# A new table for the order planner, and products that nobody reads at planned waits of TensorE

## The chip, the cores and the metric

The kernel runs on one core of a Trainium2 chip. The metric is the device time of one execution in microseconds (us), lower is better. The profiled execution of the kernel before has a span of 915.3 us.

## The reference, cut to what matters

A two-layer "perceiver" over 64 batches of 32 queries of width 128, with 257 context rows a batch, all in float32. Each layer has cross attention to the context (16 heads of depth 8), causal self attention among the 32 queries (layer 0 adds a bias from products of "lines"), and a feed-forward part in which every token goes to 2 of 8 experts:

```python
x = x + L0_xattn(layernorm(x), ctx, ctx, mask)    # scores doubled where mask is 1, -1e9 where it is 0
x = x + L0_attn(layernorm(x))                     # causal; logits + plucker bias
x = x + L0_ffn(layernorm(x))                      # gate, up, down of 2 of 8 experts
x = x + L1_xattn(layernorm(x), ctx, ctx)
x = x + L1_attn(layernorm(x))
x = x + L1_ffn(layernorm(x))                      # 2 of 8 experts, hidden width 512
```

## The kernel before, in words

Four batches (128 tokens) are a **job**; there are 16 groups of four and 2 layers, so jobs 0 to 31, of which 0 to 15 are layer 0. Three jobs are under way at a time, each in its own set of buffers (job number modulo 3, the number behind a buffer's name: `P0`, `spread1`). A job's work is cut into **steps** with a kind and a number: `kproj` and `vproj` (keys and values of the context), `ln` and `lnT` (layer norm on DVE and POOL, then a transpose on TensorE), `qproj`, `bq` (POOL spreads the queries over heads), `scores`, `soft` (DVE maximum, ACT exponential), `ptrans` (TensorE transposes the weights), `pv`, `norm`, `oproj`, then the self attention: `qk`, `kself`, `vself`, `lines`, `linesN` (a power on POOL, L1022), `linesU`, `linesT` (TensorE transposes the lines, L1185), `jlines`, `sscore` (TensorE L1201, then DVE L1473 and L1477, then POOL subtracts the maximum at L1051, then ACT L1324), `sptrans`, `spv` (TensorE L1211 and L1214), `route`. The jobs of a part are then sorted by expert into tiles of 128 tokens: `sort`, `scat` (POOL writes rows), `xload`, `wload` (an expert's weights), `tT`, `tup`, `tdown`, `ystore`, `gath` (POOL gathers, L1070), `mix`, `xstore`.

For jobs 3 to 15 the mask is made into a bias by a trip through memory with three staging buffers (in `hT`): `mload` (SP, L895), `mask` (POOL L957, then DVE L1378 and L1380), `mstore` (SP, L899), `maskin` (SP, L855). The `mload` of job n waits until the `mstore` of job n-3 has landed, the `mask` of job n waits for its `mload`.

Each engine, and the SP queue that issues the DMAs, runs its steps strictly in an order that is found when the kernel is built. `list_schedule` is a planner: it takes the durations in `step_parts`, a lag after each producer in `AFTER` (2.3 us behind an SP step, `SCATTERED` = 2.9 us behind a gather), the eight PSUM banks, and a priority for each step, and picks step by step. The priorities come from `BONUS` (by kind, layer and engine), `WHEN` (by job), `WHEN_PART`, `LAG_TILE` and `LAG`; `STICK`, `EAGER` and `REACH` weigh them. Those numbers were found by a search outside the kernel. What the planner gives is three tables: the order on each engine, the bank of each step, the place of each block of transposed weights. A step waits on semaphores for its operands in any case, so an order that differs from the plan's times costs waits only.

In a TensorE step the wait for its bank (`wait_empty`) comes first, then the wait for the operand. With four-way tiling (`TILED`: `scores`, `pv`, `vself`, `spv`) the array is used in 32-row or 32-column strips.

Of the kernel before, what the change touches and what calls it, by code (L numbers as in the profile page):

```python
# [103 lines left out]
SWITCH = 0.1  # L104
OF_PARTS = ("sort", "wload", "xload", "tT", "tup", "tdown", "ystore")
# [51 lines left out]
BEGIN = 4.0  # L157
# [317 lines left out]

def build_order():
# [27 lines left out]
BONUS = {("bo", 0, PE): 129848, ("bo", 0, DVE): 330318, ("bq", 0, POOL): 251510, ("bq", 1, POOL): 734737, ("ctx", 0,
         SP): 649010, ("ctx", 1, SP): -25006, ("gates", 1, DVE): -306123, ("gath", 0, POOL): -568621, ("gath", 1,
         POOL): 227541, ("jlines", 0, PE): 688400, ("jlines", 0, VACT): 56194, ("jlines", 0, POOL): 18229, ("kproj",
         0, PE): -85338, ("kproj", 0, VACT): -815304, ("kproj", 1, PE): -304763, ("kproj", 1, VACT): -412110,
         ("kself", 0, VACT): 384635, ("kself", 0, POOL): 125974, ("kself", 1, VACT): 452006, ("kself", 1, POOL):
         25075, ("ktail", 0, POOL): -493297, ("ktail", 1, POOL): -361727, ("lines", 0, PE): 534138, ("lines", 0,
         VACT): 168192, ("lines", 0, POOL): -49497, ("linesN", 0, DVE): -736766, ("linesN", 0, POOL): -81730,  # L510
         ("linesT", 0, PE): 233222, ("linesT", 0, VACT): 924778, ("linesT", 0, POOL): 50757, ("linesU", 0, DVE):
         34808, ("ln", 0, DVE): 422564, ("ln", 0, POOL): 117936, ("ln", 1, DVE): -22294, ("ln", 1, POOL): -93489,
         ("lnT", 0, PE): 100221, ("lnT", 0, VACT): 842051, ("lnT", 0, POOL): 226730, ("lnT", 1, PE): 387146, ("lnT",
         1, VACT): 67610, ("lnT", 1, POOL): -109974, ("mask", 0, DVE): 512120, ("mask", 0, POOL): -28273, ("maskin",
         0, SP): -43563, ("mix", 0, DVE): 141391, ("mix", 1, DVE): -499181, ("mload", 0, SP): 33598, ("mstore", 0,
         SP): -984821, ("norm", 0, DVE): 45285, ("norm", 1, DVE): -127572, ("oproj", 0, PE): 312072, ("oproj", 0,
         DVE): -480134, ("oproj", 1, PE): 356796, ("oproj", 1, DVE): 74442, ("ptrans", 0, PE): -1512, ("ptrans", 0,
         VACT): -331285, ("ptrans", 1, PE): 282838, ("ptrans", 1, VACT): -58415, ("pv", 0, PE): -74234, ("pv", 1, PE):
         -108524, ("qk", 0, PE): 73455, ("qk", 0, VACT): 530394, ("qk", 0, POOL): 970407, ("qk", 1, PE): 283379,
         ("qk", 1, VACT): 83124, ("qk", 1, POOL): 731677, ("qproj", 0, PE): 191605, ("qproj", 0, VACT): -12588,  # L520
         ("qproj", 1, PE): -127619, ("qproj", 1, VACT): 50052, ("route", 0, PE): 74535, ("route", 0, DVE): -13751,
         ("route", 0, VACT): -93191, ("route", 1, PE): 248148, ("route", 1, DVE): 391325, ("route", 1, VACT): 883527,
# [18 lines left out]
        -147314, -228919, 116349, -421386, 811398, 98610, 169698, 19154, -35215, 303319, 17886, 9466, 8888, 159182,  # L541
        441185, 219362, -363624, -378762]
WHEN_PART = [-41732, 7242, -38200, 37657, -80454, 390813]
LAG_TILE = [594, -1853, 9912, 8335, 3412, -14349]

# [1157 lines left out]
```

## Time and profile before

| what | value |
|---|---|
| median of 3 runs | 915.6 us (910.61 to 915.81) |
| the profiled execution's own time | 917.1 us |
| its span | 915.3 us |
| its granted clock, mean | 0.968 |
| TensorE busy | 800.1 us (87%) |
| POOL, DVE, ACT busy | 605.1, 639.1, 611.0 us |
| chain that ended last | PE 41%, DVE 18%, POOL 16%, issue 10%, ACT 8%, DMA 6% |

### The profile page before, as it was taken

What the parts mean: (1) busy time and instruction counts of PE and PEld (TensorE: products, weight loads), DVE (VectorE), ACT (ScalarE), POOL (GpSimd) and SP (SyncE); (2) the same over time, 40 slices, a digit from 0 to 9 for tenths busy, and PEclk for the clock granted to TensorE, in tenths of its full rate; (3) what the DMA queues carried; (4) which work ended last, traced back from release to release, by engine and by line L of the source; (5) the groups of instructions that cost most, each with busy time, mean ns of one, the idle gap of its engine ahead of it and who ended that gap; (6) DMA issues with size and microseconds to landing.
All of it is one profiled execution on the core that took longest, in us unless ns stands there. A gap on an engine that the chain in (4) does not pass through costs nothing.

```text
span 915.3 us, 27761 instructions
## 1 busy us (share of the span) xinstructions
PE 800.1 (87%) x9592; PEld 628.2 (69%) x9592; DVE 639.1 (70%) x2233; ACT 611.0 (67%) x1995; POOL 605.1 (66%) x837
## 2 busy tenths in 40 slices
PE   6894888799887899998898999988898999998997
PEld 4663566567556777776665787766566787877886
DVE  2763666676786598786586686888776787636776
ACT  4991677688677477766679557876687777644321
POOL 6477967867788866677978661478587654336432
PEclk9997999999899999999989999999899999999999
DMA  8853111021241355133104275112151344777886
GB/s 229 259 134 111 47 54 48 29 68 25 69 148 51 104 151 138 56 101 87 46 14 154 73 210 151 56 53 88 31 172 41 96 133 134 217 223 244 243 276 212
DMA packets 73240, 109.33 MB, mean 119 GB/s; under 512 B 9232, under 2 KB 53392, under 8 KB 72976
## 3 DMA queue, kind: packets, MB, share of 16 engines
q1 hardware_dynamic: 69264, 99.68, 36.5%
q0 software_dynamic: 3840, 7.87, 2.8%
q8 instruction: 80, 1.31, 0.6%
q14 instruction: 56, 0.46, 0.2%
HBM read 92.04 MB, written 15.48 MB: 117 GB/s over the span
## 4 chain that ended last, share of the span: by engine, by line
PE 41%; DVE 18%; POOL 16%; issue 10%; ACT 8%; DMA 6%; SPq 0%; POOLq 0%; DVEq 0%; ACTq 0%
PE bank L1246 6%; PE bank L1141 6%; PE bank L1254 5%; PE bank L1134 4%; POOL rows L1060 4%; PE bank L1201 4%; DMA yb<-made,row 3%; PE bank L1154 3%; DVE P L1408 3%; PE bank L1103 3%; PE bank L1110 2%; ACT P L1289 2%; DVE heads L1431 2%; ACT PT L1300 2%; POOL rstd L964 2%
## 5 line engine op out<-in xcount | busy, mean ns | idle before, releaser
L1141 PE MATMUL bank<-cst,P 128*128 128x128 f32 x1024 | 155.5, 283 | 10.6 <-ACT P L1292 5.5
L1300 ACT COPY PT<-bank 128x512 f32<-128x512 f32 x256 | 148.6, 594 | 21.6 <-PE bank L1141 20.0
L1141 PEld LDWEIGHTS bank<-cst,P 128*128 128x128 f32 x1024 | 114.9, 143 | 49.0 <-issue 29.4
L1289 ACT ACTIVATE P<-P,nmax 128x257 f32<-128x257 f32 x256 | 131.2, 515 | 20.5 <-DVE nmax L1408 20.3
L1292 ACT ACTIVATE P<-bank,nmax 128x257 f32<-128x257 f32 x256 | 123.8, 492 | 26.5 <-DVE nmax L1412 26.0
L1408 DVE CUSTOM_DVE_ANT_0 P<-bank,maskb 128x257 f32<-128x257 f32 x256 | 112.3, 476 | 17.0 <-PE bank L1134 16.9
L1412 DVE TENSOR_REDUCE nmax<-bank 128x1 f32<-128x257 f32 x256 | 96.0, 413 | 24.9 <-PE bank L1134 24.6
L1134 PE MATMUL bank<-KT,spread 32*128 32x257 f32 x1024 | 93.9, 436 | 15.2 <-ACT PT L1300 5.1
L1254 PE MATMUL bank<-blob,hT 128*128 128x128 f32 x648 | 91.7, 283 | 7.9 <-DVE hT L1579 4.1
L1246 PE MATMUL bank<-xgT,blob 128*128 128x128 f32 x704 | 92.8, 278 | 1.7 <-DVE nmax L1408 0.5
L1070 POOL DMA_INDIRECT yb<-made,row x60 | 59.6, 993 | 51.4 <-DMA made<-yt 24.6
L1254 PEld LDWEIGHTS bank<-blob,hT 128*128 128x128 f32 x648 | 80.4, 194 | 14.8 <-issue 8.5
L1246 PEld LDWEIGHTS bank<-xgT,blob 128*128 128x128 f32 x704 | 85.0, 193 | 5.8 <-issue 3.4
L998 POOL TENSOR_TENSOR spread<-qs,cst 128x512 f32<-128x512 f32 x64 | 66.6, 1042 | 31.2 <-ACT qs L1283 19.3
L1154 PE MATMUL bank<-PT,V 128*32 128x128 f32 x2048 | 72.8, 284 | 5.2 <-ACT PT L1300 4.5
L1060 POOL DMA_INDIRECT rows<-xnall,row x60 | 60.3, 1004 | 25.2 <-issue 16.2
L1103 PE MATMUL bank<-ctxT,wsq 128*128 128x512 f32 x128 | 68.5, 634 | 3.2 <-DMA ctxT<-ctx_in 3.0
L1134 PEld LDWEIGHTS bank<-KT,spread 32*128 32x128 f32 x1024 | 42.9, 188 | 39.7 <-issue 23.8
L1110 PE MATMUL bank<-wsq,ctxT 128*128 128x128 f32 x512 | 69.4, 285 | 0.3 <-ACT hT L1344 0.3
L1154 PEld LDWEIGHTS bank<-PT,V 128*32 128x32 f32 x2048 | 55.0, 113 | 20.1 <-ACT PT L1300 10.2
L1110 PEld LDWEIGHTS bank<-wsq,ctxT 128*128 128x128 f32 x512 | 63.8, 198 | 5.5 <-issue 5.0
L990 POOL TENSOR_TENSOR xpb<-xall,bo 128x128 f32<-128x128 f32 x64 | 29.0, 455 | 54.8 <-DVE xall L1455 51.0
(150 smaller groups left out, 1812.8 us busy)
## 6 DMA issues: line engine op xcount, KB each, us to landing
blob<-blob_in SPq DMA_DIRECT2D x58, 578.0 KB, 4.7
blob<-blob_in SPq DMA_DIRECT2D x46, 384.0 KB, 3.7
ctxT<-ctx_in SPq DMA_DIRECT2D x32, 512.0 KB, 3.7
maskb<-bias SPq DMA_DIRECT2D x52, 129.0 KB, 2.8
xg<-rows SPq DMA_DIRECT2D x88, 64.0 KB, 2.7
made<-yt SPq DMA_DIRECT2D x88, 64.0 KB
bias<-hT SPq DMA_DIRECT2D x13, 129.0 KB, 2.9
hT<-mask_in SPq DMA_DIRECT2D x13, 128.5 KB, 2.2
```

What stands on the lines that cost most here:

```text
L1060: pool.indirect_dma_start(out=rows_d[p % 2], out_offset=bass.IndirectOffsetOnAxis(ap=row[p][:, k:k + 1], axis=0), in_=xnall[:, g, :], in_o ...
L1110: ins = nc.tensor.matmul(ps[:, k * 128:k * 128 + 128], ctxT[s][:, a:a + 128], w(f"v{l}"), start=True, stop=True)
L1134: nc.tensor.matmul(bank[bank_of[step, g]][:, 0:SK], BQ[s][rows, m, :, :], KT[s][rows, m, :], start=True, stop=True, tile_position=(32 * g, ...
L1141: ins = nc.tensor.transpose(ps[:, k * 128:k * 128 + 128], P[s][:, 2 * m + k // 2, (k % 2) * 128:(k % 2) * 128 + 128], ident)
L1154: ins = nc.tensor.matmul(ps[32 * g:32 * g + 32, 128 * b:128 * b + 128], V[s][:, 2 * b + k, 32 * g:32 * g + 32], PTH[:, place_of[n, b][0], ...
L1246: ins = nc.tensor.matmul(ps[:, k * 128:k * 128 + 128], blob[q % NW][:, k * 128:k * 128 + 128], tokens, start=True, stop=True)
L1254: ins = nc.tensor.matmul(ps[:, 0:128], hT[:, q % NH, k * 128:k * 128 + 128], blob[q % NW][:, 512 + 128 * k:640 + 128 * k], start=(k == 0), ...
L1289: nc.scalar.activation(P[s][:, m, :], P[s][:, m, :], ACT.Exp, bias=nmax[s][:, m:m + 1], scale=-1.0, accum_out=sums[s][:, m:m + 1]).then_in ...
L1292: nc.scalar.activation(P[s][:, m, :], ps[:, 0:SK], ACT.Exp, bias=nmax[s][:, m:m + 1], accum_out=sums[s][:, m:m + 1]).then_inc(exp_done[s], 1)
L1300: nc.scalar.copy(PT[:, where, m % 2 * 512:m % 2 * 512 + 512], ps[:, :]).then_inc(pt_done[s], 1)
L1408: nc.vector.tensor_tensor_reduce(P[s][:, m, :], ps[:, 0:SK], mbias[s][:, b, :], mscale[s][:, b:b + 1], LOWEST, ALU.add, ALU.min, nmax[s][: ...
L1412: nc.vector.tensor_reduce(nmax[s][:, m:m + 1], ps[:, 0:SK], X, ALU.max, negate=True).then_inc(max_done[s], 1)
```

## The change

Two things. All numbers of the planner's table are replaced; the planner, its durations and its lags are as before, so the same 4852 steps come out in another order. And a new function `idle_before` goes through the plan: where TensorE, with the step's bank free, would sit idle for more than 0.4 us before a step that is not tiled, it notes 0.9 of that time divided by 0.227 us. As many products of the 128x128 identity with itself are then issued in front of the step's operand wait, into the bank that the step overwrites.

```diff
+IDLE, FILLED = 0.4, 0.9
...
+def idle_before(names, by_start, start, slots, occ, nbank, frees, frees_k):
+
+    warm, free, bank_free = {}, BEGIN, [BEGIN] * 8
+    for x in by_start:
+        kind, n, m, e = names[x]
+        if e == PE:
+            t = max([free] + [bank_free[slots[x][k]] for k in range(nbank[x])])
+            if nbank[x] and kind not in TILED and start[x] - t > IDLE:
+                warm[kind, n, m] = int((start[x] - t) * FILLED / MM)
+            free = start[x] + occ[x]
+        if frees[x] >= 0:
+            for k in range(nbank[frees[x]]):
+                if frees_k[x] in (-1, k):
+                    bank_free[slots[frees[x]][k]] = start[x] + occ[x] + 0.1
+    return warm
...
+    warm = idle_before(names, by_start, start, slots, occ, nbank, frees, frees_k)
...
-STICK = 2.2546
-EAGER, REACH, LAG = 0.0446394, 0.0699, 84.67
+STICK = 1.3707
+EAGER, REACH, LAG = 0.0002527, 0.0413, -1165.03
...
-WHEN_PART = [-41732, 7242, -38200, 37657, -80454, 390813]
+WHEN_PART = [-56001, -52110, 365, 10526, 75115, 338127]
...
+                for _ in range(warm.get(step, 0) if have_constants else 0):
+                    nc.tensor.matmul(ps[:, 0:128], ident, ident, start=True, stop=True)
```

The new table of counts has 36 entries with 94 products; the first entry (three, before `tails`) stands ahead of the constants and is not issued, so 91 products are, at 35 places (40 of them at 16 `ptrans` steps). Of these 75 lie in front of steps 7 to 355 of TensorE's 1279, in the first third of the program.

**Place 1: POOL around the self softmax of job 0.** Before, with buffer numbers; L957 on `hT` is a `mask` step, L1051 is the subtraction for job 0.

```order
L957 TENSOR_SCALAR hT<-hT 128x257
L990 TENSOR_TENSOR xpb1<-xall,bo 128x128
L962 TENSOR_TENSOR veps1<-mv1,cst 128x1
L964 TENSOR_TENSOR rstd1<-veps1,cst 128x1
L977 COPY KT2<-ktail 128x4
L971 TENSOR_SCALAR xn1<-xall,mv1,rstd1 128x128
L957 TENSOR_SCALAR hT<-hT 128x257
L1051 TENSOR_TENSOR P0<-P0,nmax0 128x512
L957 TENSOR_SCALAR hT<-hT 128x257
```

And now (L976 is the `mask` step, L1070 the subtraction):

```order
L1009 TENSOR_TENSOR xpb1<-xall,bo 128x128
L981 TENSOR_TENSOR veps1<-mv1,cst 128x1
L983 TENSOR_TENSOR rstd1<-veps1,cst 128x1
L976 TENSOR_SCALAR hT<-hT 128x257
L990 TENSOR_SCALAR xn1<-xall,mv1,rstd1 128x128
L976 TENSOR_SCALAR hT<-hT 128x257
L1070 TENSOR_TENSOR P0<-P0,nmax0 128x512
L996 COPY KT2<-ktail 128x4
L1026 TENSOR_TENSOR heads2<-heads2,vtail 128x128
L1017 TENSOR_TENSOR spread1<-qs1,cst 128x512
```

Before, seven `mask` steps (jobs 3 to 9) stand ahead of the subtraction of job 0, the last directly ahead of it; now five do (jobs 3 to 7). The masks of jobs 8 to 12 moved behind it, and follow each other with little between them:

```order
L976 TENSOR_SCALAR hT<-hT 128x257
L1009 TENSOR_TENSOR xpb2<-xall,bo 128x128
L981 TENSOR_TENSOR veps0<-mv0,cst 128x1
L983 TENSOR_TENSOR rstd0<-veps0,cst 128x1
L976 TENSOR_SCALAR hT<-hT 128x257
L990 TENSOR_SCALAR xn0<-xall,mv0,rstd0 128x128
L1070 TENSOR_TENSOR P1<-P1,nmax1 128x512
L976 TENSOR_SCALAR hT<-hT 128x257
L1017 TENSOR_TENSOR spread0<-qs0,cst 128x512
L976 TENSOR_SCALAR hT<-hT 128x257
```

These are `mask` 8, 9, 10 and 11, with the second layer norm's `xpb` of job 2, layer norm and query spread of job 3, and the subtraction of job 1 between them.

**The SP queue at the same place.** Before (L855 `maskin`, L899 `mstore`, L895 `mload`, L841 a context load):

```order
L841 DMA ctxT<-ctx_in 128x1024
L855 DMA maskb<-bias 32x4x258 x4
L899 DMA bias<-hT 128x258
L895 DMA hT<-mask_in 128x257
L899 DMA bias<-hT 128x258
L895 DMA hT<-mask_in 128x257
```

And now (L860 the context load, L918 `mstore`, L914 `mload`, L874 `maskin`):

```order
L860 DMA ctxT<-ctx_in 128x1024
L918 DMA bias<-hT 128x258
L914 DMA hT<-mask_in 128x257
L918 DMA bias<-hT 128x258
L914 DMA hT<-mask_in 128x257
L874 DMA maskb<-bias 32x4x258 x4
L918 DMA bias<-hT 128x258
L914 DMA hT<-mask_in 128x257
```

Before, the load for `mask` 9 is the last of the rows shown, behind the store of job 7, the load of job 10 and the store of job 6. Now it is the second load shown, right behind the store of job 6; and the context load of job 7, which before came after the store of job 5 and the load of job 8, is now ahead of both.

**Place 2: TensorE at the self attention of job 1.** Before: the transpose of the lines, the last layer norm of job 0, `jlines`, `route`, `sscore` of job 1 (eight rows, of which the first two are shown), then job 3's first layer norm.

```order
L1162 MATMUL bank<-wsq,heads 128x128
L1185 MATMUL bank<-cst,lp 128x128
L1120 MATMUL bank<-cst,xnall 128x128
L1190 MATMUL bank<-P,jscaled 128x128
L1219 MATMUL bank<-wsq,xnT 128x8
L1201 MATMUL bank<-P,spread 128x128
L1201 MATMUL bank<-P 128x128
...
L1120 MATMUL bank<-cst,xn 128x128
L1123 MATMUL bank<-xnT,wsq 128x128
```

And now:

```order
L1183 MATMUL bank<-wsq,heads 128x128
L1115 MATMUL bank<-cst 128x128 x3
L1206 MATMUL bank<-cst,lp 128x128
L1141 MATMUL bank<-cst,xnall 128x128
L1211 MATMUL bank<-P,jscaled 128x128
L1240 MATMUL bank<-wsq,xnT 128x8
L1115 MATMUL bank<-cst 128x128 x6
L1222 MATMUL bank<-P,spread 128x128
L1222 MATMUL bank<-P 128x128
...
L1115 MATMUL bank<-cst 128x128 x9
L1141 MATMUL bank<-cst,xn 128x128
L1115 MATMUL bank<-cst 128x128 x2
L1144 MATMUL bank<-xnT,wsq 128x128
```

The steps stand in the same order; 3, 6, 9 and 2 identity products (L1115) are new in front of four of them, each group ahead of the wait for the operand.

## Rows read from the trace of the kernel before

**Rows 1.** The page, part 1: busy us, share, instructions.

```profile
PE 800.1 (87%) x9592; PEld 628.2 (69%) x9592; DVE 639.1 (70%) x2233; ACT 611.0 (67%) x1995; POOL 605.1 (66%) x837
```

**Rows 2.** Windows of the span: length, busy time of each engine, granted clock, DMA.

```profile
core 0: us, PE busy (x) PEld busy (x) DVE busy (x) ACT busy (x) POOL busy (x), PEclk, DMA share, GB/s
62.00:125.00 63.00, 41.82 (x538) 31.95 (x536) 33.48 (x123) 30.43 (x92) 46.03 (x63) 0.89 0.30 87
125.00:300.00 175.00, 148.16 (x1874) 108.33 (x1875) 121.00 (x479) 132.70 (x425) 138.80 (x191) 0.97 0.21 62
...
800.00:915.30 115.30, 99.92 (x1021) 91.32 (x1020) 70.91 (x235) 41.37 (x147) 49.11 (x58) 0.98 0.78 240
```

**Rows 3.** Timeline of TensorE, 62 to 92 us: start, us, row, idle before.

```profile
68.97 1.08 PE L1154 MATMUL bank<-PT,V 128*32 128x128 f32 x32
...
77.54 0.66 PE L1211 MATMUL bank<-P,VB 128*32 128x32 f32 x32 [7.49 <-issue]
...
88.27 0.30 PE L1185 MATMUL bank<-cst,lp 128*128 128x128 f32 x1 [4.70 <-DVE lp L1467]
```

**Rows 4.** Timeline of POOL and DVE in that stretch.

```profile
57.35 1.09 POOL L957 TENSOR_SCALAR hT<-hT 128x257 f32<-128x257 int32 x1
...
64.72 0.69 DVE L1477 TENSOR_REDUCE nmax<-P 128x16 f32<-128x512 f32 x1
...
73.91 1.10 POOL L957 TENSOR_SCALAR hT<-hT 128x257 f32<-128x257 int32 x1 [8.32 <-DMA hT<-mask_in]
74.98 1.05 POOL L1051 TENSOR_TENSOR P<-P,nmax 128x512 f32<-128x512 f32 x1
...
84.85 2.91 POOL L1022 TENSOR_TENSOR lrn<-lss,cst 128x16 f32<-128x16 f32 x1
```

**Rows 5.** Timeline of the SP queue in that stretch.

```profile
68.36 0.35 SPq L895 DMA_DIRECT2D hT<-mask_in  x1
68.76 0.43 SPq L899 DMA_DIRECT2D bias<-hT  x1
71.85 0.33 SPq L895 DMA_DIRECT2D hT<-mask_in  x1
```

**Rows 6.** Windows exactly at stretches of half clock: the first two, then the sum over the five before 311 us.

```profile
75.17:82.00 6.83, 4.46 (x80) 4.00 (x81) 4.28 (x11) 2.17 (x6) 6.67 (x10) 0.50 0.54 154
88.82:95.65 6.83, 5.37 (x22) 4.69 (x22) 2.43 (x10) 1.05 (x5) 6.37 (x10) 0.50 0.07 20
...
sum 27.31, PE 22.77 PEld 19.25 DVE 11.58 ACT 5.08 POOL 23.55; mean PE 4.55 PEld 3.85 DVE 2.32 ACT 1.02 POOL 4.71
```

**Rows 7.** The same view with the seven later stretches too (12 in all): the sum.

```profile
sum 58.04, PE 52.30 PEld 41.88 DVE 28.46 ACT 24.08 POOL 43.97; mean PE 4.36 PEld 3.49 DVE 2.37 ACT 2.01 POOL 3.66
```

**Rows 8.** Chain that ended last: start, us, what; sixteen records are eight products.

```profile
91.35 3.75 PE bank L1201 x16
...
559.96 1.79 PE bank L1246 x16
```

**Rows 9.** Timeline of TensorE: the other long waits at untiled steps.

```profile
91.35 0.77 PE L1201 MATMUL bank<-P,spread 128*128 128x128 f32 x2 [1.13 <-POOL P L1040]
...
168.13 0.30 PE L1120 MATMUL bank<-cst,xn 128*128 128x128 f32 x1 [1.72 <-POOL xn L971]
...
231.52 0.46 PE L1162 MATMUL bank<-wsq,heads 128*128 128x128 f32 x2 [1.17 <-DVE heads L1451]
...
435.33 0.30 PE L1120 MATMUL bank<-cst,xnall 128*128 128x128 f32 x1 [1.70 <-POOL xnall L971]
```

**Rows 10.** Waits of TensorE over the whole span: us in total, times, longest us.

```profile
PE bank L1141 <- ACT P L1292: 5.5, 7, 1.7
...
PE bank L1141 <- ACT P L1289: 3.4, 7, 0.9
```

**Rows 11.** Timeline of TensorE and SP at the end.

```profile
904.80 2.05 PE L1254 MATMUL bank<-blob,hT 128*128 128x128 f32 x8 [2.32 <-DVE hT L1579]
...
901.00 12.67 SPq L929 DMA_DIRECT2D out<-xall  x13
```

More of the change, by code:

```diff
@@ L498, in build_order @@
             held[places[x]] = (j, m // 2)
-    return orders, banks, place_of
-STICK = 2.2546
-EAGER, REACH, LAG = 0.0446394, 0.0699, 84.67
[L504 to L522, printed above, removed]
-         ("scat", 0, POOL): 83840, ("scat", 1, POOL): -255534, ("scores", 0, PE): 53821, ("scores", 1, PE): 316881,
-         ("sel", 0, DVE): 202549, ("sel", 0, POOL): -435666, ("sel", 1, DVE): 535326, ("sel", 1, POOL): -37030,
-         ("soft", 0, DVE): -21057, ("soft", 0, VACT): -82661, ("soft", 1, DVE): 348791, ("soft", 1, VACT): 269910,
-         ("sort", 0, PE): 244998, ("sort", 0, DVE): 974971, ("sort", 1, PE): 541580, ("sort", 1, DVE): 213420,
-         ("sptrans", 0, DVE): 145510, ("sptrans", 1, DVE): -723303, ("spv", 0, PE): 676836, ("spv", 1, PE): 39832,
-         ("sscore", 0, PE): 24681, ("sscore", 0, DVE): 476848, ("sscore", 0, VACT): 174592, ("sscore", 0, POOL):
-         -90939, ("sscore", 1, PE): 134441, ("sscore", 1, DVE): -256467, ("sscore", 1, VACT): 367161, ("sscore", 1,
-         POOL): 432369, ("tT", 0, PE): -176910, ("tT", 0, VACT): -135381, ("tT", 1, PE): -474180, ("tT", 1, VACT):
-         67042, ("tails", 0, PE): 307233, ("tails", 0, DVE): -380686, ("tails", 1, PE): 428476, ("tails", 1, DVE):
-         -102626, ("tdown", 0, PE): -77185, ("tdown", 0, DVE): -86514, ("tdown", 1, PE): 61936, ("tdown", 1, DVE):
-         300499, ("tup", 0, PE): -122667, ("tup", 0, DVE): -159725, ("tup", 0, VACT): -47072, ("tup", 1, PE): -138814,
-         ("tup", 1, DVE): 372011, ("tup", 1, VACT): -688728, ("vproj", 0, PE): 14491, ("vproj", 0, VACT): -927301,
-         ("vproj", 1, PE): -460303, ("vproj", 1, VACT): -800468, ("vself", 0, PE): 138090, ("vself", 0, VACT):
-         -121547, ("vself", 0, POOL): 57482, ("vself", 1, PE): 151898, ("vself", 1, VACT): 198287, ("vself", 1, POOL):
-         -29981, ("wload", 0, SP): -153446, ("wload", 1, SP): -55710, ("xload", 0, SP): -621447, ("xload", 1, SP):
-         -28663, ("xpb", 0, POOL): 235169, ("xpb", 1, POOL): -463641, ("xstore", 1, SP): -610750, ("ystore", 0, SP):
-         -97667, ("ystore", 1, SP): 334107, ("zero", 0, SP): 521442}
@@ L549 @@
+WHEN = [810570, 436586, -216605, -130601, -88512, 95458, -10400, 133018, 169636, 69149, 103297, 100188, -54272,
+        121634, -97445, -252846, 80370, -373124, 759648, 29454, 307840, -92524, -227443, 181875, 4634, 159256,
+        -125819, 148992, 501972, 40132, -316798, -335008]
+WHEN_PART = [-56001, -52110, 365, 10526, 75115, 338127]
+LAG_TILE = [3155, -255, 8195, 6684, -244, -19028]
 WCOL = {}
@@ L562, in perceiver @@
 def perceiver(nc, x_d, ctx_d, tail_d, mask_d, wsq_d, blob0_d, blob1_d, const_d, bcol_d, brow_d, rows_d, made_d, bias_d, out_d):
[L563 removed]
+    orders, bank_of, place_of, warm = build_order()
     bank_fills = [[] for _ in range(8)]
```

42 lines of the change are left out of this document (37 added, 5 removed).

## The prediction

> **What bounds the kernel now.** I read the busy times first. TensorE is busy 87% of the span, the next engine 70% [rows 1], and the work on it is the same before and after, so the time can fall only by TensorE's idle time (915.3 - 800.1 = 115.2 us) and by what it runs at half clock. Then the windows: where is that idle time? In 62 to 125 us TensorE is idle 21.2 of 63 us; in 125 to 300 us 26.8 of 175; in the last 115 us 15.4 [rows 2]. So the densest idle time is at 62 to 125 us, at jobs 0 to 3 of layer 0. The timeline there shows two holes: 7.49 us ahead of `spv` of job 0 and 4.70 us ahead of `linesT` of job 1 [rows 3]. The profile puts the first down to "issue", that is, it sees no releaser. The other engines' rows show it: DVE had the maximum of job 0 ready at 65.4, but POOL subtracted it only at 74.98, since it stood idle 8.32 us in a `mask` step ahead, waiting for that mask's load [rows 4]. That load was issued at 71.85, behind the load of job 10 (68.36) and the store of job 6 (68.76), which had to land [rows 5]. One late load on POOL's queue thus stopped every engine. Last, the clock: it was 0.50 in 12 stretches of 58.04 us together, with 52.30 us of TensorE work in them [rows 7]; the first begins 5 us after TensorE had gone idle at 70.05 [rows 3, 6].
>
> **The change part by part.** The sum goes against the profiled execution's own 917.1 us, which is 1.5 us above the median of the runs shown.
>
> *The mask load.* `mask` 8 and 9 are now behind the subtraction of job 0, the load of job 9 is ahead of the load of job 10 on SP, and the last of the five masks that stay ahead had run by 58.4 us before [rows 4]. So the 7.49 us go: **-7.5**. Bounds: 0 (another wait takes exactly its place) and -8.3 (POOL's whole wait). I take TensorE's own, since it is the engine that ends the time. With it goes the reason for the first half-clock stretch: 4.46 us of TensorE work ran there [rows 6], of which half is excess: **-2.2** (bounds 0 and -2.2).
>
> *`linesT` of job 1.* Before, from the subtraction's start to this transpose took 88.27 - 74.98 = 13.3 us [rows 3, 4]. The chain is POOL's: spreads, lines, the power of 2.91 us. Two `mask` steps of 1.10 us leave that stretch, so its operand comes 11.1 us after the subtraction. TensorE begins `spv` 2.6 us after the subtraction (77.54 - 74.98) and now has some 7.2 us of work up to `linesT`: `spv`, three `ptrans`, four `vproj` of 0.9 us each, a `pv` of 1.08, two `oproj`. It comes there after 9.8 us and waits 1.3 in place of 4.70: **-3.4** (bounds 0 and -4.7).
>
> *What is late next.* Two new waits. Ahead of job 3's first `lnT` nine products stand; before there was no wait worth a row, as TensorE was itself late. On POOL two masks, an `xpb` and a layer norm now come before it. Nine products are 9 x 0.224 = 2.0 us, and I take that as the wait. Then masks 8 to 12 come close together on POOL. A staging buffer's round is the store's issue, its landing, the next load (68.76 to 73.91, 5.15 us [rows 4, 5]) and 1.10 us of POOL with some 0.8 us of DVE and handing over: 7.1 us. POOL's work between `mask` 9 and `mask` 12 (two more masks, the subtraction of 1.05, a spread, two layer norms' parts) is about 7 us, so each of the later ones may wait 0 to 3 us; behind them wait the layer norms of jobs 1 and 2. I take 1.5. Together **+3.5**; bounds 0 and +8.3, the stall over again.
>
> *The products.* Sixteen records, eight products, of 128x128 take 1.79 us at full clock [rows 8], so 0.224 us each, and 3.75 us at half clock. 91 products are 20.4 us of TensorE. How much lies in idle time? The counts come from planned waits, so I held plan against trace: the same rule on the order before would put 6 products before `sscore` of job 1 (1.34 us; the trace has 1.13), 6 before `lnT` 1 of job 5 (1.34; 1.72), 5 before `oproj` of job 8 (1.12; 1.17), 4 before `lnT` 2 of job 14 (0.90; 1.70) [rows 9], and 22 at `linesT` (4.93; 4.70) [rows 3]. At large waits the plan is good. At the small ones it is less so: the `ptrans` steps get 40 products, 9.0 us, while all waits of `ptrans` for ACT in the whole run were 8.9 us [rows 10]. I take a fifth of the 20.4 us as not covered: **+4.0**, bounds 0 and +20.4. The cover is the wait for the operand; where the operand is early or the bank late, the products stand in the open.
>
> *The rest of the order.* The rule would put 127 products on the order before and puts 94 on this one. 13 of the 33 fewer are around job 1's self attention, counted above; 20 x 0.224 = 4.5 us of planned waits are gone elsewhere. The plan does not know a stall like the first, so I take **-3.0**; bounds -9 (twice that) and +4.7 (one more hole like that at `linesT`).
>
> *The clock.* In the first third 22.77 us of work ran at half clock [rows 6], 11.4 us of excess, of which 2.2 are counted. The products keep TensorE at work in planned holes of up to 2 us, but most idle time there is in waits too short for the rule or tiled. I take **-2.5**; bounds 0 and -9.2. After 315 us there are few products and nothing changes. The Trainium skill (TensorE: Matmul & The Clock Gate, Part 1, The HAM clock gate) says that the ramp penalty is under 1% of a typical kernel's span; by that the whole kernel could win back at most 9.2 us, and this term would be about -1, the sum 907.5. The rows speak for more here: half of 52.30 is 26.2 us, 2.9% of the span.
>
> *The end.* `mix` of job 28 still stands ahead of the `tup` on DVE for which TensorE waits 2.32 us [rows 11], so that stays. All 16 output stores now follow the last weight load, where 13 did, which took 12.67 us with the waits [rows 11]. The three more cost SP 3 x 0.43 us, hidden as the last store waits for the last sum; at most +1.3 without that cover. I take 0.
>
> Sum: 917.1 - 7.5 - 2.2 - 3.4 + 3.5 + 4.0 - 3.0 - 2.5 = **906.0 us**.
>
> **The rivals.**
> A. *The gain is given back by POOL.* POOL is busy 46.0 of 63 us in that stretch, more than TensorE [rows 2], and the masks only moved. SP has the context load of job 7 ahead of the store of job 5 now: until job 4's values are out, all mask traffic behind it stands. If the mask waits cost the upper bound 8.3 in place of 3.5 and nothing comes from the rest (0 for -3.0), the time is 906.0 + 4.8 + 3.0 = 914. Against it: two masks fewer ahead of the subtraction. Chance 0.20.
> B. *Slower: the products stand in the open.* Their place is `ptrans`, `qproj` and `lnT`, where the bank wait comes first and a late bank leaves the products behind the operand. All 20.4 us open is 16.4 more than taken: 922.4; with the clock term at 0, 925. It decides as soon as 13 us more than I take are open (against the mark of 924.8), or if the masks cost 8.3 as well, from 8 us on. Against it: the agreement at five large waits. Chance 0.11.
> C. *The clock stays full and the order is good.* The products take TensorE through all holes of the first third: 6.7 us more (-9.2 for -2.5), and half of the other excess of the order term, 2 us: 897. In its favour, the first fall stands behind the idle stretch from 70.05 us. The Trainium skill (same page and part) says that the throttled state is the default and activity releases it; by that rule the products would do just this. Chance 0.18.
> D. *The change does not do what it says.* The table only shuffles steps of equal worth, and the stall comes back at another late load: 915 to 917. Chance 0.05.
> The forecast has 0.46.
>
> **How the numbers follow.** 1% of 915.6 is 9.2 us, about what a measurement of this kernel can tell from no change; the marks are 906.4 and 924.8. The forecast's own range is 901 to 912, and a little over half of it (0.28 of 0.46) lies below 906.4. Faster: 0.28 + 0.18 (C) = 0.46. Same: 0.18 + 0.20 (A) + 0.05 (D) = 0.43. Slower: 0.11 (B). For 8 in 10 the range takes in A, most of C and the milder half of B: 895 to 920.
>
> **What would show it.** Right: in the profile after, POOL's longest wait for a mask load is under 3 us, `spv` of job 0 has no idle time ahead, `linesT` of job 1 runs by 80 us, TensorE's idle time in 62 to 125 us is under 14 us with the products counted as busy, and half clock in the first third is under 20 us. Wrong: a POOL wait of 5 us or more in masks 8 to 15; TensorE waits for operands in the first third that vanish less than the products add (its busy time there grows by 17 us in any case, 75 x 0.224, so the stretch up to step 355 must not be longer than before); new holes after 315 us, where I assume none.

## The result, and the profile after

The change takes the kernel from 915.7 us (median, 910.61 to 917.29) to **885.4 us** (882.98 to 888.43). The ratio is 0.9672, with a 95% interval of 0.9623 to 0.972. The forecast was 906.0 us, the range 895 to 920. So the sign was right, and the time lies 9.6 us below the range. The profiled execution took 882.98 us, its span is 881.2 us and its mean granted clock 0.992 (0.968 before).

The page of the kernel after, part 1, beside [rows 1]:

```profile
PE 799.9 (91%) x9774; PEld 635.9 (72%) x9774; DVE 638.7 (72%) x2233; ACT 608.5 (69%) x1995; POOL 605.9 (69%) x837
```

TensorE has 182 records more (91 products, two records each), and yet its busy time is 799.9 us against 800.1. The products use about 20 us, and about 20 us that other work took longer at half clock are gone. The other engines are as before. Windows, beside [rows 2]:

```profile
core 0: us, PE busy (x) PEld busy (x) DVE busy (x) ACT busy (x) POOL busy (x), PEclk, DMA share, GB/s
62.00:125.00 63.00, 55.06 (x720) 41.79 (x719) 42.63 (x159) 42.21 (x128) 54.10 (x72) 1.00 0.35 103
125.00:300.00 175.00, 156.69 (x1948) 118.24 (x1947) 121.46 (x472) 126.64 (x407) 142.20 (x198) 0.98 0.23 67
765.90:881.20 115.30, 101.08 (x1065) 92.45 (x1064) 74.29 (x247) 49.27 (x173) 52.04 (x61) 1.00 0.76 237
```

TensorE is idle 7.9 us in 62 to 125 us, where it was 21.2 us, and its clock is full there, where it was 0.89. POOL does 8 us more in that stretch, and its waits for mask loads there shrank. Waits of POOL from 40 to 125 us, before and then after (us in total, times, longest):

```profile
POOL hT L957 <- DMA hT<-mask_in: 10.7, 3, 8.3
```

```profile
POOL hT L976 <- DMA hT<-mask_in: 1.2, 3, 0.7
```

POOL's timeline from 56 to 76 us, L976 the `mask` step and L1070 the subtraction of job 0, beside [rows 4]:

```profile
59.02 1.09 POOL L976 TENSOR_SCALAR hT<-hT 128x257 f32<-128x257 int32 x1
61.25 1.10 POOL L976 TENSOR_SCALAR hT<-hT 128x257 f32<-128x257 int32 x1 [0.34 <-DMA hT<-mask_in]
62.31 1.05 POOL L1070 TENSOR_TENSOR P<-P,nmax 128x512 f32<-128x512 f32 x1
```

The subtraction now runs at 62.31 us, 12.7 us earlier. The load that POOL waits for at 61.25 us (that of `mask` 7) was issued 2.2 us before; the context load (L860) and a store come behind it. The SP queue, beside [rows 5]:

```profile
56.18 0.34 SPq L918 DMA_DIRECT2D bias<-hT  x1
59.02 0.35 SPq L914 DMA_DIRECT2D hT<-mask_in  x1
59.47 1.80 SPq L874 DMA_DIRECT2D maskb<-bias  x4
61.37 0.38 SPq L860 DMA_DIRECT2D ctxT<-ctx_in  x1
```

And the clock, beside [rows 6, 7]: windows at the stretches of half clock. There are two, and a rest of 0.1 us at the end, in the whole span, 13.7 us with 11.75 us of TensorE work, where it was 58.04 us with 52.30.

```profile
268.50:275.30 6.80, 5.19 (x29) 3.87 (x30) 4.40 (x19) 2.11 (x9) 5.14 (x4) 0.50 0.26 91
463.10:469.90 6.80, 6.56 (x36) 5.13 (x36) 2.97 (x11) 4.96 (x18) 5.95 (x8) 0.50 0.77 282
sum 13.70, PE 11.75 PEld 9.00 DVE 7.37 ACT 7.07 POOL 11.09; mean PE 3.92 PEld 3.00 DVE 2.46 ACT 2.36 POOL 3.70
```

At the first of the two, TensorE stands before a `scores` step (L1155, tiled, so the rule puts no product there). The wait came with the new order (a_noprod has it too, before none of `scores` behind "issue" was over 0.5 us):

```profile
269.48 1.24 PE L1155 MATMUL bank<-KT,spread 32*128 32x257 f32 x8 [2.69 <-issue]
```

Milestones say where the gain arises. They are the times at which TensorE starts a step in the profiled executions:

| start of | before | new order, no products | after | lead of after |
|---|---|---|---|---|
| `route` of job 0 | 89.7 | 75.0 | 75.3 | 14.4 |
| `route` of job 1 | 108.5 | 95.9 | 92.0 | 16.5 |
| first `sort` | 252.1 | 238.5 | 234.7 | 17.4 |
| second `sort` | 474.8 | 455.0 | 453.1 | 21.7 |
| fourth `sort` | 789.2 | 768.6 | 758.9 | 30.3 |
| end of its work | 912.6 | 892.9 | 878.2 | 34.4 |

Half of the lead of `after` is there at 235 us. The other half comes later, where the forecast had nothing. The order without products is 13.6 us ahead at the first `sort` and 19.7 us at the end.

### The profile page after: what moved, and what is told of

The parts are those of the page before. It is cut to its first block, busy times and chain, and to the rows that moved or that the text cites. A ratio compares the mean times of both kernels' runs of the same rounds, so it can differ in the third digit from the quotient of the medians.

```text
span 881.2 us, 28093 instructions
## 1 busy us (share of the span) xinstructions
PE 799.9 (91%) x9774; PEld 635.9 (72%) x9774; DVE 638.7 (72%) x2233; ACT 608.5 (69%) x1995; POOL 605.9 (69%) x837
## 4 chain that ended last, share of the span: by engine, by line
PE 46%; DVE 17%; POOL 15%; issue 9%; ACT 6%; DMA 5%; SPq 1%; POOLq 0%; DVEq 0%; ACTq 0%
PE bank L1267 7%; PE bank L1162 6%; PE bank L1275 6%; PE bank L1155 5%; POOL rows L1079 4%; PE bank L1222 4%; PE bank L1175 3%; PE bank L1131 3%; PE bank L1124 2%; DVE heads L1452 2%; DMA yb<-made,row 2%; DVE P L1429 2%; ACT P L1310 1%; ACT PT L1321 1%; PE bank L1183 1%
## 5 line engine op out<-in xcount | busy, mean ns | idle before, releaser
L1321 ACT COPY PT<-bank 128x512 f32<-128x512 f32 x256 | 150.4, 597 | 16.4 <-PE bank L1162 14.2
L1162 PE MATMUL bank<-cst,P 128*128 128x128 f32 x1024 | 153.4, 280 | 4.1 <-ACT P L1313 1.2
L1310 ACT ACTIVATE P<-P,nmax 128x257 f32<-128x257 f32 x256 | 131.6, 518 | 22.4 <-DVE nmax L1429 21.7
L1162 PEld LDWEIGHTS bank<-cst,P 128*128 128x128 f32 x1024 | 115.4, 143 | 37.0 <-issue 19.5
L1155 PE MATMUL bank<-KT,spread 32*128 32x257 f32 x1024 | 93.1, 433 | 21.5 <-DVE nmax L1429 3.4
L1433 DVE TENSOR_REDUCE nmax<-bank 128x1 f32<-128x257 f32 x256 | 95.6, 413 | 17.6 <-PE bank L1155 17.4
L1275 PE MATMUL bank<-blob,hT 128*128 128x128 f32 x648 | 89.5, 280 | 4.8 <-DVE hT L1600 4.1
L1089 POOL DMA_INDIRECT yb<-made,row x60 | 59.4, 990 | 37.7 <-DMA made<-yt 13.3
L1155 PEld LDWEIGHTS bank<-KT,spread 32*128 32x128 f32 x1024 | 42.4, 186 | 46.8 <-issue 29.1
L1175 PE MATMUL bank<-PT,V 128*32 128x128 f32 x2048 | 69.0, 275 | 5.1 <-ACT PT L1321 4.8
L1175 PEld LDWEIGHTS bank<-PT,V 128*32 128x32 f32 x2048 | 52.4, 109 | 18.4 <-ACT PT L1321 10.9
```

The costliest lines, as they stand in the source:

```text
L1155: nc.tensor.matmul(bank[bank_of[step, g]][:, 0:SK], BQ[s][rows, m, :, :], KT[s][rows, m, :], start=True, stop=True, tile_position=(32 * g, ...
L1162: ins = nc.tensor.transpose(ps[:, k * 128:k * 128 + 128], P[s][:, 2 * m + k // 2, (k % 2) * 128:(k % 2) * 128 + 128], ident)
L1175: ins = nc.tensor.matmul(ps[32 * g:32 * g + 32, 128 * b:128 * b + 128], V[s][:, 2 * b + k, 32 * g:32 * g + 32], PTH[:, place_of[n, b][0], ...
L1275: ins = nc.tensor.matmul(ps[:, 0:128], hT[:, q % NH, k * 128:k * 128 + 128], blob[q % NW][:, 512 + 128 * k:640 + 128 * k], start=(k == 0), ...
L1310: nc.scalar.activation(P[s][:, m, :], P[s][:, m, :], ACT.Exp, bias=nmax[s][:, m:m + 1], scale=-1.0, accum_out=sums[s][:, m:m + 1]).then_in ...
L1321: nc.scalar.copy(PT[:, where, m % 2 * 512:m % 2 * 512 + 512], ps[:, :]).then_inc(pt_done[s], 1)
```

## The experiments

Two theories stood at first. **By the order:** the gain is the new table's, and the products pay for little. **By the clock:** the products keep TensorE's clock up and give much of it. Experiments on the kernel before and the kernel after separate the two, then each is cut into parts. Ratios are to the kernel before on the same chip, with 95% intervals.

### The new order without products, and products on the old order

a_noprod: `after` with no product issued.

```diff
-                for _ in range(warm.get(step, 0) if have_constants else 0):
+                for _ in range(0):
```

> The new order without any identity product. Theory 1 (the products buy the clock): the granted clock falls back from 0.99 to about 0.97, some 60 us of half clock come back with about 20 us of excess, of which the order's own gain of 13 us (idle time without products: 101.7 against 115.2 us) is kept: 898 to 905 us. Theory 2 (the new order itself has so few long holes that the clock stays up): clock 0.98 or more and 883 to 890 us. Theory 3 (the products cost about what they bring): 883 to 890 with the clock down.

Measured: 895.5 us (892.44 to 897.36), ratio 0.9741 [0.9712, 0.977], clock 0.969 to 0.977.

b_oldprod: `after` with the table of before, so the old order and the 124 products that the rule puts on it.

```diff
-STICK = 1.3707
+STICK = 2.2546
...
```

> The order before with the products that the rule puts on it: 124 at 44 places. Theory 1: the clock rises from 0.968 to about 0.985 and the time falls by 10 to 18 us, to 898 to 906. Theory 2: 124 products are 28 us of TensorE, nearly all inside waits; little changes, 912 to 920, and the clock stays near 0.97.

Measured: 909.9 us, ratio 0.9907 [0.9882, 0.9932], clock 0.985 to 0.987.

The order alone wins 22 us (895.5 against 917.6 for the kernel before, measured beside it). In the two profiled executions 14 of the 19.7 us between the spans are idle time of TensorE that went (115.2 to 101.1 us); the other 5.6 are busy time, as less of its work ran at half clock. The products win 10.1 us more by the medians (885.4 against 895.5), 6.3 by the two ratios; on the old order 7.7 by the medians and 8.5 by the ratio. Both theories hold, and both terms had been taken too small. What a product does is seen at job 1's `sscore` (L1222). TensorE's timeline in a_noprod:

```profile
74.96 0.29 PE L1240 MATMUL bank<-wsq,xnT 128*128 128x8 f32 x2
76.78 0.77 PE L1222 MATMUL bank<-P,spread 128*128 128x128 f32 x2 [1.53 <-POOL P L1059]
77.34 0.64 PE L1222 MATMUL bank<-P 128*128 128x128 f32 x2
77.76 0.63 PE L1222 MATMUL bank<-P,spread 128*128 128x128 f32 x2
...
79.90 0.64 PE L1222 MATMUL bank<-P 128*128 128x128 f32 x2
80.93 0.45 PE L1141 MATMUL bank<-cst,xn 128*128 128x128 f32 x1 [0.40 <-POOL xn L990]
```

and after, with six products ahead of `sscore` and nine ahead of `lnT` of job 3:

```profile
75.29 0.29 PE L1240 MATMUL bank<-wsq,xnT 128*128 128x8 f32 x2
75.43 1.58 PE L1115 MATMUL bank<-cst 128*128 128x128 f32 x12
77.11 0.46 PE L1222 MATMUL bank<-P,spread 128*128 128x128 f32 x2
77.40 0.39 PE L1222 MATMUL bank<-P 128*128 128x128 f32 x2
...
78.74 0.39 PE L1222 MATMUL bank<-P 128*128 128x128 f32 x2
78.97 2.17 PE L1115 MATMUL bank<-cst 128*128 128x128 f32 x18
81.16 0.33 PE L1141 MATMUL bank<-cst,xn 128*128 128x128 f32 x1
```

Two things are to be read. The step ahead (L1240) starts 0.33 us later after than in a_noprod, and `sscore` too (77.11 against 76.78): six products of 1.58 us lie in 1.53 us of idle time and cost nothing. The nine fill a hole of which 0.40 us is left in a_noprod, since there the work ahead ran at half clock (0.63 us a pair against 0.39): they stand in the open (2.17 us), but `sscore` ahead of them took 1.7 us less, and `lnT` starts at 81.16 against 80.93. In a_noprod the half clock lasts on:

```profile
75.90:96.40 20.50, 15.57 (x133) 10.67 (x134) 12.35 (x44) 6.88 (x24) 16.45 (x23) 0.50 0.36 119
```

15.57 us of work at half clock in this window is 7.8 us of excess. `after` has none here, and it is 3.9 us ahead at job 1's `route`.

### The masks

c_swap: the order before, with only POOL's `mask` 9 moved behind the subtraction of job 0.

```diff
+    row_of = orders[POOL]
+    row_of.remove(("mask", 9, 0))
+    row_of.insert(row_of.index(("sscore", 0, 0)) + 1, ("mask", 9, 0))
```

> The order before with one step moved: on POOL the mask step of job 9 stands behind the subtraction of job 0 and not ahead of it. My step on the mask load says that TensorE's 7.49 us hole ahead of spv of job 0 goes, and with it the first stretch of half clock (2.2 us): 905 to 908. The rival: POOL is the bound up to 125 us and the same mask load stops it two steps later, so nothing is won: 913 to 916.

Measured: 913.9 us, ratio 0.9952 [0.9919, 0.9985]. The subtraction moved from 75 to 65 us, some 4 us were won, and the hole stayed nearly whole (6.83 us for 7.49). Rows of its POOL, DVE and TensorE:

```profile
65.12 1.04 POOL L1054 TENSOR_TENSOR P<-P,nmax 128x512 f32<-128x512 f32 x1
...
74.04 2.15 POOL L960 TENSOR_SCALAR hT<-hT 128x257 f32<-128x257 int32 x2 [7.88 <-DMA hT<-mask_in]
75.18 0.42 DVE L1381 TENSOR_REDUCE hT<-hT 128x1 f32<-128x257 f32 x1 [9.72 <-POOL hT L960]
...
76.51 0.66 PE L1214 MATMUL bank<-P,VB 128*32 128x32 f32 x32 [6.83 <-issue]
```

DVE has its own `mask` 9 ahead of `sptrans` of job 0, so it waited 9.72 us for POOL, which waited 7.88 us for the same load. One late load stops every queue that holds a piece of its step; the move on one queue left most of the wait and changed which engine is named.

c2_masks: the order before, with `mask` 8 to 12 behind the subtraction on POOL and DVE, and the mask loads and stores of SP in the new order (the context loads keep nearly their old places). h_masksprod: the same with the 124 products of b_oldprod.

```diff
+    for e, moves in ((POOL, ((("mask", 8, 0), ("xpb", 3, 0)), (("mask", 9, 0), ("jlines", 1, 0)),
...
+                     (DVE, ((("mask", 8, 0), ("ln", 2, 1)), (("mask", 9, 0), ("route", 0, 0)),
...
+        for step, behind in moves:
+            orders[e].remove(step)
+            orders[e].insert(orders[e].index(behind) + 1, step)
+    sp[4:40] = [("ctx", 4, 0), ("ctx", 5, 0), ("ctx", 3, 0), ("mload", 5, 0), ("mload", 4, 0), ("mload", 3, 0),
...
```

> The order before, with only the mask trips of jobs 8 to 12 placed as in the new order, on all three queues: on POOL and DVE masks 8 to 12 behind the subtraction of job 0 and spread over the next steps, on SP the load of job 9 right behind the store of job 6; no products. The POOL step alone had won 4 us, as the late load then held DVE and POOL just behind. Theory M (the mask load is the hole, on whichever queue it stands): the new order's 15 us up to the route step of job 0 come nearly whole, of which 10 to 14 stay: 902 to 908 us. Rival N (the gain of that stretch needs the new places of vproj, ptrans and soft as well): 911 to 915.

> The order before, with the mask trips moved (alone: 908.5 us against 915.9) and the products of the rule on the order before (alone: 909.9 against 917.6). If moving the masks shortens the wait but the clock then falls for 24 us there, the products should be worth more on top of it than alone: 894 to 900 us, clock 0.985. If the two gains are the same gain twice (the products fill the hole that the masks leave): 903 to 909.

Measured: c2_masks 908.5 us, ratio 0.9904 [0.9863, 0.9946]; h_masksprod 904.4 us, 0.9876 [0.9825, 0.9928]. POOL's only wait for a mask load from 40 to 125 us is 0.9 us, and the hole ahead of `spv` is gone (it starts at 67.22 us, no idle time before it). The one ahead of `linesT` of job 1 is not. From c2_masks, POOL's wait and TensorE's row:

```profile
POOL hT L974 <- DMA hT<-mask_in: 0.9, 1, 0.9
...
77.09 0.45 PE L1202 MATMUL bank<-cst,lp 128*128 128x128 f32 x1 [5.20 <-DVE lp L1484]
```

`route` of job 0 starts 11.1 us earlier than before, `route` of job 1 only 4.9 us: 23.9 us of half clock follow from 76.0 us on, the first of it during that 5.20 us hole. Between the two `route` steps 18.0 us of TensorE's work ran at half clock, where it was 4.5 before. Half of the difference, 6.7 us, is about the 6.2 us lost. The masks are worth 7 to 9 us, a third of what the order wins.

h_masksprod has the products on top of that and wins only 4.1 us more by the medians, 2.6 by the ratios. That is within the noise, though its granted clock is 0.987 to 0.990 against 0.964 to 0.977. So moving the masks and adding the products, worth some 8 us each alone, are worth 11 together on the old order: part of the two gains is the same gain.

### Where the rest of the order's gain lies

The planned start of each step cuts the two orders nearly at the same set of steps at 115 us and at 270 us. So the new order can be used ahead of a cut and the old one behind it, or the other way round, with the banks of the plan that a step comes from. All three have no products. The edit is shown for n_new270; m_new115 has 115 in place of 270, and o_old270 has 'old' and 'new' exchanged.

```diff
+CUTS = [('new', 270), ('old', 1000000000.0)]
...
+    for which, until in CUTS:
+        start = plans[which][0]
+        part = sorted((x for x in range(n) if x not in done and start[x] < until), key=lambda x: start[x])
+        merged += part
+        done.update(part)
```

> The new table's order for all steps planned in its first 115 us (up to job 1's route and a little behind it), the order before for all others, no products. Theory: the new order wins where the late mask load had stopped every engine, and at the next steps; up to job 1's route it was 12.6 us ahead of the kernel before (108.5 against 95.9 us), so about 915.6 - 12 = 903 us. Rival: as with the mask moves alone, part of it is lost again to half clock in the next 100 us: 908 or more.

> The new order up to 270 us of its plan (all of the first part's attention, 365 of TensorE's 1279 steps), the order before behind it, no products. Theory: 13.6 us ahead at the first sort (252.1 against 238.5 us) and nothing behind: 902 us. Rival 1: all of the 20 us lie here, since the late part only carries the lead on: 896. Rival 2: a lead does not carry, the order behind has other limits: 908 or more.

> The order before up to 270 us of its plan, the new one behind it, no products. If the parts add up and the first third holds 13.6 of 20 us: 915.6 - 6.5 = 909. If all lies in the first third: 915. If the late order is worth more than the marks in the traces showed: below 906.

| kernel | new order | median, us | ratio |
|---|---|---|---|
| m_new115 | to 115 us | 910.1 | 0.9921 [0.9891, 0.9951] |
| n_new270 | to 270 us | 905.5 | 0.9856 [0.9786, 0.9925] |
| o_old270 | behind 270 us | 907.4 | 0.9876 [0.9806, 0.9947] |
| a_noprod | all | 895.5 | 0.9741 [0.9712, 0.977] |

m_new115 came out as its rival had it. n_new270 lies between its theory and rival 2, and o_old270 near the 909 us of parts that add up. The halves cut at 270 us do add up: 1.44% and 1.24% make 2.68%, and the whole is 2.59%. Of the 22 us some 13 lie ahead of 270 us and 10 to 11 behind. The traces give less behind: the lead of a_noprod grows from 13.6 us at the first `sort` to 19.7 at the end, by 6. The intervals of n_new270 and o_old270 are 6 us wide to either side, so the shares are rough; but both exclude no gain. The share up to 115 us is not to be had from m_new115. Its 7 us are no more than the masks alone give, but TensorE has two waits just behind the joint that neither of the joined orders has there, 5.6 us together:

```profile
124.59 0.30 PE L1213 MATMUL bank<-cst,xnall 128*128 128x128 f32 x1 [2.74 <-POOL xnall L1062]
127.78 1.11 PE L1234 MATMUL bank<-cst,P 128*128 128x128 f32 x4 [2.89 <-ACT KT L1365]
```

In the whole order no single wait explains the rest. The waits of TensorE over the whole span, before and then in a_noprod (us in total, times, longest):

```profile
PE bank L1162 <- DVE heads L1433: 10.6, 20, 1.5
PE bank L1120 <- POOL xn L971: 10.6, 11, 1.9
```

```profile
PE bank L1183 <- DVE heads L1454: 7.3, 17, 1.2
PE bank L1141 <- POOL xn L990: 7.2, 8, 3.1
```

These two kinds lose some 3 us each, spread over many places. Others lose more (L1162 behind L1451 goes from 7.0 to 1.8 us, `linesT` from 7.0 to 2.5), and some grow (`scores` behind "issue" from 0.9 to 3.3). Which steps of the table do it stays open.

### Which products, and how many

p_n270prod is n_new270 with the products of the new plan up to the cut (75 issued).

```diff
-WITH_PRODUCTS = ()
+WITH_PRODUCTS = ('new',)
```

> As the new order up to 270 us with the order before behind it, and with the products of the new plan in that part (78 noted, three of them before the constants and not issued, 75 issued). If early products work as they did in the whole new order: 2 us below the same order without them. If what matters is that the clock stays up, and the order behind happens to leave it alone: 6 to 10 us below. If they stand in the open: above it by some of 17 us.

Measured: 900.3 us (895.79 to 907.35), ratio 0.9811 [0.9721, 0.9901], 4 to 5 us below n_new270, clock 0.979 to 0.987 against 0.966 to 0.972. The time alone doesn't tell the two apart, as their intervals overlap; the clock does.

The others change the counts on the new order: e_first and f_late keep the products ahead of or behind TensorE's step 356, g_long those of three or more (53 products in the end), j_less and i_short change the rule, d_double doubles it. Their edits in this order:

```diff
+    for step in orders[PE][356:]:
+        warm.pop(step, None)
```

```diff
+    for step in orders[PE][:356]:
+        warm.pop(step, None)
```

```diff
+    warm = {step: count for step, count in warm.items() if count > 2}
```

```diff
-IDLE, FILLED = 0.4, 0.9
+IDLE, FILLED = 0.4, 0.7
```

```diff
-IDLE, FILLED = 0.4, 0.9
+IDLE, FILLED = 0.25, 0.9
```

```diff
-IDLE, FILLED = 0.4, 0.9
+IDLE, FILLED = 0.4, 1.8
```

k_else puts as many (94) at steps at least three ahead of the planned waits, where none is planned.

```diff
+        at = max(orders[PE].index(step) - 3, 4)
+        while (orders[PE][at] in warm or orders[PE][at] in elsewhere or orders[PE][at][0] in TILED
+               or not banks_of(*orders[PE][at])):
+            at += -1 if at > 8 else 1
+        elsewhere[orders[PE][at]] = count
+    warm = elsewhere
```

> The new order with twice the products (rule 1.8 in place of 0.9 of the planned wait): about 190, some 21 us more of TensorE. If the products lie inside waits that are no longer than planned, the second half stands in the open: up to 21 us slower, 895 to 906, clock no better than 0.99. If real waits are longer than planned or other engines bound those places, under 5 us slower: 885 to 890.

> The new order with products only in front of steps 7 to 355 (75 of 91). With all of them the kernel took 885.4 us at clock 0.990, without any 895.5 at 0.972. Theory P (a product keeps the clock only where it stands): the falls after 300 us come back, clock 0.978 or so, 888 to 893 us. Theory Q (the sixteen late products do nothing, the late falls depend on where the holes fall in time): 884 to 888, clock 0.988.

> The new order with only the sixteen products behind step 355, at eight places. In the trace without products the clock fell seven times after 460 us, and most of the 10 us between the two kernels arose after 460. Theory P: the late falls are gone, 887 to 891. Theory Q: nothing but their own 3 us, 893 to 898.

> The new order with products only where the rule puts three or more (55 at 15 places). If the clock hangs on the long holes alone, the clock stays at 0.99 and some 2 us of exposed products go: 882 to 885. If the many short holes matter too, clock 0.98 and 887 to 892.

> The new order with the same counts of products (94), each group three or more TensorE steps ahead of the planned wait, in front of steps without one. Theory W (what counts is that they fill waits): they cost their full 21 us against the kernel without any (895.5), clock still 0.97 to 0.98: 908 to 917. Theory V (their presence near the hole keeps the clock, and TensorE has slack): 890 to 900 at clock 0.985 or more.

> The new order with products also at planned waits of 0.25 to 0.4 us: 112 in the table in place of 94. In the trace of the changed kernel only 14 us at half clock are left, 6 us of excess, so at most 3 us can be won, and 4 us of products come on top, half of them covered: 884 to 888. If 882 or less, the short holes matter to the clock.

> The new order with 0.7 of the planned wait in place of 0.9: 68 products in the table, at the same 36 places. About 4 us of the products stood in the open; with 26 fewer most of that goes: 882 to 885 if the clock stays at 0.99. If the clock needs the holes filled to the end: 0.98 and 886 to 890.

H is the time at half clock, 2 x (1 - clock) x time, as a mean over a kernel's runs.

| kernel | products | median, us | ratio | H, us |
|---|---|---|---|---|
| a_noprod | 0 | 895.5 | 0.9741 | 49 |
| f_late | 16 | 895.5 | 0.9742 | 46 |
| g_long | 53 | 888.1 | 0.9674 | 26 |
| j_less | 65 | 888.9 | 0.971 | 31 |
| e_first | 75 | 893.7 | 0.9729 | 34 |
| after | 91 | 885.4 | 0.9672 | 18 |
| k_else | 94 | 899.1 | 0.9809 | 34 |
| i_short | 108 | 889.1 | 0.9708 | 26 |
| d_double | 198 | 897.6 | 0.9766 | 18 |

The intervals of the ratios are 0.003 to 0.006 to either side, so g_long, j_less, i_short and after aren't told apart. By the ratios alone e_first isn't either, but its four runs (891.39 to 894.68 us) all lie above those of after (882.98 to 888.43). g_long and j_less come out in the second of their two cases, d_double in the first of its two, and k_else has theory V's time at a lower clock than V names.

**The price of a product.** `after` and d_double have the same clock. 107 more products cost 12.2 us by the medians (8.6 by the ratios), so 0.08 to 0.11 us each, a third to a half of the 0.224 us one takes, although they go beyond the planned waits. With the intervals of the two ratios it could be 0.03 to 0.13. Twice the count gives nothing back.

**The worth of the clock.** A straight line through the mean times of the nine kernels has 0.64 us of time for each us of H and 0.11 us for each product (largest miss 3.3 us, at k_else). The same fit on the 36 single runs has 0.47 and 0.08 (standard errors 0.07 and 0.015). So 31 us of H less are worth 15 to 20 us, and 91 products cost 7.6 to 10 us of it. This is a fit over few kernels, and not a proof: among the runs of one kernel, time rises less with H (0.20 to 0.37 us for each us, in the sets of ten and more runs of c2_masks, m_new115 and the kernel before). The Trainium skill (TensorE: Matmul & The Clock Gate, Terms) puts the penalty at the throttled time times one minus the ratio of the clocks, which is 0.5 per us here; the single runs agree, the kernel means lie above.

**The place of the products.** k_else issues as many as `after`, and takes 13.7 us longer by the medians, 12.5 by the ratios. Part of that is the products' own time: its five groups from 71.9 to 80.3 us take 5.9 us in all, little of it covered by waits, and `route` of job 0 comes at 80.3 us, 5.0 us later than in `after`, before any half clock. Then it has 13.7 us of half clock from 87.6 us on, where `after` has none. It loses 3.6 us (6.2 by the ratios) to no products at all, though it issues 21 us of TensorE work more. Its H is 34 us against 49, so products outside the planned waits raise the clock too, only less.

**Early and late products.** e_first wins 1.9 us over no products, f_late none, both together 10.1 (1.1, 0 and 6.3 by the ratios). So e_first comes out nearer to theory P and f_late as theory Q has it, and neither theory holds for both. The profiled e_first follows `after` within 0.3 us until job 16's `route` at 457 us, past eight of the sixteen late products, which thus cost nothing and gave nothing up to there. Then half clock comes that `after` does not have, 27 us more in the whole span, and e_first ends its work 10.9 us later. One of its two longest stretches begins at 684.6 us. Windows of 660 to 690 us, `after` and then e_first:

```profile
660.00:690.00 30.00, 26.55 (x378) 20.78 (x376) 21.79 (x67) 22.87 (x79) 22.91 (x33) 1.00 0.15 49
```

```profile
660.00:690.00 30.00, 24.60 (x347) 19.01 (x345) 17.76 (x61) 22.68 (x77) 22.74 (x34) 0.91 0.14 45
```

TensorE did 378 records here against 347. But e_first comes into this window 3.3 us late, and in it stands a wait that is longer than in `after` and ends before the clock falls:

```profile
683.09 0.30 PE L1143 MATMUL bank<-cst,xn 128*128 128x128 f32 x1 [2.33 <-POOL xn L992]
```

In `after` this wait is 0.57 us. So the window shows the clock and a wait together. That the missing 16 products matter through the clock fits the 27 us, and is not shown by itself. Why each fall comes where it does was not settled.

## Why the prediction missed

Its numbers for the first 125 us hold. POOL's longest wait for a mask load is 0.7 us (under 3 was named), `spv` of job 0 has no idle time ahead, `linesT` of job 1 runs at 74.22 us (by 80), TensorE is idle 7.9 us (under 14), half clock in the first third is 6.8 us (under 20). Of the signs against it only a small one came: a new wait of 2.11 us at 509 us. What failed is what stands outside that stretch, and how much a full clock gives.

| step of the sum | predicted | what the runs showed |
|---|---|---|
| mask load, first half clock, `linesT`, new waits | -9.6 (-7.5 - 2.2 - 3.4 + 3.5) | -7 to -9 (c2_masks) |
| rest of the order | -3.0, bound -9 | about -13 to -15 (22 for a_noprod less the masks), some of it clock |
| products in the open | +4.0 | +6 by the holes, 7.6 to 10 by the fits |
| the clock | -2.5, bound -9.2 | about -14 to -20 by what the products win and cost |
| products and clock together | +1.5 | -6 to -10 |

*The masks.* The sum came out right by luck, as its parts did not. In c2_masks the hole of 7.49 us is gone, as forecast. But the wait ahead of `linesT`, which was to shrink by 3.4 us, is 5.20 us there (4.70 before). It took the same 13.3 us from the subtraction to this transpose as before; only with the rest of the new order is the wait 0.98 us (a_noprod). The new waits are far below the 3.5 us taken: POOL waits for mask loads three times, 1.2 us in all, in `after`. And the first half clock did not go with the first hole: c2_masks has half clock from 76.0 us, beginning in the hole that stayed, and a_noprod, where both holes are gone or small, has 20.5 us of it from 75.9 us. The step "2.2 us of half clock go with the hole" is wrong without the products.

*The rest of the order* is the largest miss. The step was to count the products that the rule puts on each order (33 fewer) and to take a part of the difference as waits gone. The rule sees only planned idle time of over 0.4 us at untiled steps. The gain is in waits of many kinds, and partly in the clock: 5.6 of the 19.7 us between the profiled spans are busy time. Of the whole order's gain 6 us by the traces, or 10 to 11 by o_old270, lie behind 270 us, where the forecast counted nothing. Neither bound reached there. The lower end of 895 us was made from these bounds and fell with them.

*The products in the open.* At the 35 places the trace of a_noprod has 17.4 us of idle time ahead of the step, of which the counts, at 0.224 us a product, cover 14.4. So 6.0 of the 20.4 us are open, and 4.0 was taken. By d_double and the fits a product costs 0.08 to 0.11 us, so 7.6 to 10 us: part of what is covered is not free either. Nine products took 2.17 us, 0.24 each where 0.224 was taken.

*The clock.* The step counted only the excess of the first third and took "most idle time there is in waits too short for the rule or tiled" as a reason for -2.5. It also held that "after 315 us there are few products and nothing changes". The products took half clock out of the whole span: 55.1 us in the profiled a_noprod, 13.7 after, and behind the first `sort` 34.1 against 13.7. Of the 26.2 us of excess in the rows before, 5.9 are left. The prediction had that figure in its own rows (half of 52.30) and set a bound on a third of it. The Trainium skill (TensorE: Matmul & The Clock Gate, Part 1) has the ramp penalty under 1% of a typical kernel's span; it says so of the slow matmuls at a kernel's start, and the prediction read it as a bound on the whole span. In the rows before, all half clock comes later than 75 us, and its excess is 2.9% of the span. The products won 0.7 to 1.1% net of their own cost.

*The rivals.* C (897 us, clock full and order good) named the right mechanism with 0.18, and it was 12 us too long for the same two reasons. A, B and D did not happen: POOL gives nothing back in the first 125 us, and the products pay though some are open.

## What to carry to other kernels

When one late load stops one engine, look at each queue that holds a piece of the same step; the wait is removed by moving the load and all its consumers, not one of them. Closing a hole can be followed by more half clock than before, which takes part of the gain back, so read the granted clock behind the place and not only the wait. Two orders joined at a cut can wait at the joint, so look there before a share of the gain is given to a part. A change of a whole order is to be costed over the whole span: a bound drawn from the one hole that the trace shows says nothing of the many small waits.

## What the runs showed of the hardware

A product of the 128x128 identity into a bank that is overwritten anyway cost by estimate a third to a half of its own time even beyond the planned waits (0.08 to 0.11 of 0.224 us, d_double against `after`), and none of the 16 other kernels was faster than the one with 91. Runs of the same kernel scatter with the granted clock (before: 908.87 us at 0.977, 920.28 at 0.959), so kernels some 3 us apart need more than four runs. Half clock came back through the whole span of a kernel whose TensorE is busy 87% of it, and closing the long holes did not remove it: in the profiled execution it is 58.5 us before, 58.6 in c2_masks, 55.1 in a_noprod and 13.7 after. The kernels without products all have 54 us or more there, those with products 13.7 to 44.4.
